# Second layer's experts over four, two and two batches, with the last norm in two passes per batch

**Profiler page.** The page is one execution under the profiler, slowest core; times in us unless marked ns, Lnnn a source line. Parts: engine busy times, 40 slices in busy tenths (PEclk is TensorE's granted clock), DMA queues, the critical chain, the costliest instruction groups (busy, mean ns, idle before and its releaser), DMA issues.

```text
span 713.4 us, 12911 instructions
## 1 busy us (share of the span) xinstructions
PE 636.6 (89%) x4686; PEld 446.7 (63%) x4686; DVE 469.8 (66%) x1003; ACT 427.8 (60%) x992; POOL 245.8 (34%) x203
## 2 busy tenths in 40 slices
PE   3988898888888899799999999999989969999994
PEld 2434555655567676655667687777656656777773
DVE  5979999999998698753477656564476852114113
ACT  2677989989896377322246476666578733433331
POOL 1048888888797243100011112111134530000000
PEclk9989999999999799989999999999989989999998
DMA  7032323323320190000000000000000000000000
GB/s 244 0 102 91 115 82 100 112 82 104 97 81 2 66 429 7 2 0 1 1 1 1 1 1 2 1 1 1 1 1 2 2 2 0 1 1 16 1 0 16
DMA packets 14641, 31.59 MB, mean 44 GB/s; under 512 B 2307, under 2 KB 5235, under 8 KB 13939
## 3 DMA queue, kind: packets, MB, share of 16 engines
q1 hardware_dynamic: 14579, 30.77, 12.9%
HBM read 29.98 MB, written 0.79 MB: 43 GB/s over the span
## 4 chain that ended last, share of the span: by engine, by line
PE 56%; DVE 14%; issue 13%; ACT 13%; POOL 3%; DMA 1%; POOLq 0%; DVEq 0%; SPq 0%; ACTq 0%
PE ps L1723 47%; ACT ps L1530 4%; ACT w_f L1541 3%; DVE arena L864 3%; PE ps L1817 3%; ACT arena L1530 2%; PE ps L1975 1%; PE ps L2248 1%; ACT arena L1541 1%; DVE ps L857 1%; PE ps L2128 1%; DVE w_f L813 1%; PE ps L2129 1%; DVE arena L1248 1%; POOL rstd L1322 1%
## 5 line engine op out<-in xcount | busy, mean ns | idle before, releaser
L1723 PEld LDWEIGHTS ps<-w_f,arena 128*128 128x128 f32 (+2 forms) x1064 | 109.9, 172 | 45.5 <-issue 36.1
L1723 PE MATMUL ps<-w_f,arena 128*128 128x128 f32 (+2 forms) x1064 | 117.6, 278 | 3.4 <-DVE arena L1260 1.5
L864 DVE TENSOR_TENSOR_SCAN arena<-ps,w_f 128x1024 f32<-128x1024 f32 x48 | 107.6, 2271 | 1.0 <-issue 0.7
L1579 ACT ACTIVATE arena<-ps 128x512 f32<-128x512 f32 (+4 forms) x140 | 66.5, 504 | 47.9 <-PE ps L1723 18.9
L1716 ACT ACTIVATE arena<-ps,cols 128x512 f32<-128x512 f32 x64 | 43.6, 686 | 64.3 <-PE ps L1723 64.3
L1817 PE MATMUL ps<-consts,arena 128*128 128x128 f32 x384 | 56.4, 278 | 25.5 <-ACT w_f L1541 14.6
L1723 PE MATMUL ps<-arena 77*32 77x128 f32 (+7 forms) x808 | 72.0, 345 | 2.5 <-ACT arena L1465 1.1
L1087 DVE SCALAR_TENSOR_TENSOR arena<-ps,arena 128x128 f32<-128x128 f32 x64 | 18.0, 344 | 81.1 <-PE ps L1723 81.1
L1817 PEld LDWEIGHTS ps<-consts,arena 128*128 128x128 f32 x384 | 42.6, 141 | 44.6 <-ACT w_f L1541 21.1
L1336 POOL TENSOR_TENSOR w_f<-arena,w_f 128x1024 f32<-128x1024 f32 x24 | 58.0, 2447 | 27.9 <-DVE arena L813 27.0
L1723 PE MATMUL ps<-x_kv_input_t,w_f 128*128 128x512 f32 x128 | 67.1, 609 | 0.3 <-DVE small L1272 0.3
(11 more groups left out here) (284 smaller groups left out, 1235.7 us busy)
## 6 DMA issues: line engine op xcount, KB each, us to landing
w_f<-b_c_rows SPq DMA_DIRECT2D x48, 256.0 KB, 3.2
w_f<-in_w_f SPq DMA_DIRECT2D x1, 4548.0 KB
arena<-b_c_rows SPq DMA_DIRECT2D x16, 256.0 KB, 3.6
w_f<-in_w_f SPq DMA_DIRECT2D x1, 3072.0 KB, 10.4
rows<-in_rows SPq DMA_DIRECT2D x1, 1216.0 KB, 9.5
w_m<-in_w_m SPq DMA_DIRECT2D x1, 1088.0 KB, 6.6
w_m<-in_w_x SPq DMA_DIRECT2D x1, 1024.0 KB, 13.4
residual<-in_x SPq DMA_DIRECT2D x1, 512.0 KB, 4.0
```

The source lines that it names most:

```text
L864: dve.tensor_tensor_scan(HB[n % RING].rearrange("p c n -> p (c n)")[:, way], decay[:, way], added[:, way], 0.0, ALU.mult, ALU.add).then_in ...
L1579: act.activation(dst, src, func, **k).then_inc(*L_["act"].did(step, n))
L1723: return pe.matmul(out_, lhs, rhs, start=start, stop=stop, **k)
```

**Timings so far.**

| | before |
|---|---|
| median of 3 runs | 713.81 us (713.01 to 714.86) |
| profiled execution: time, span | 715.21 us, 713.4 us |
| mean granted clock of TensorE | 0.97 |
| PE busy | 636.6 us (89%) |
| DVE busy | 469.8 us (66%) |
| ACT busy | 427.8 us (60%) |
| POOL busy | 245.8 us (34%) |

**Reference program.**

```python
probs = softmax(xa @ gate_w + gate_b)                    # [tokens, 8]
y = sum(probs[..., e:e+1] * (relu(xa @ w1[e] + b1[e]) @ w2[e] + b2[e]) for e in range(8))   # w1: 128x512, w2: 512x128
out = x + layernorm(xa + y) * ln2_g + ln2_b
```

**Change tried.** The second layer's experts run over three parts, of batches 0 to 3, 4 and 5, and 6 and 7, instead of two halves; the hidden products, relus and accumulations of the last two parts are over two batches. Each part has its own power and its own store. The norm's end becomes, per batch, `(XA - mean) * ln2_g`, which doesn't wait for the power, and then `that * rstd + X`.

```diff
@@ -603,27 +603,27 @@
         def units(n):
             return [(h, e, c) for h in range(2) for e in range(E0) for c in range(n)]
 
-        def moe_steps(name, n, ahead, first, act_unit, second, half):
-
-            us = units(n)
-            hidden = [("hg",) + u for u in us]
+        F1_PARTS = [range(0, 4), range(4, 6), range(6, 8)]
+        f1_units = [(p, e, c) for p in range(len(F1_PARTS)) for e in range(E1) for c in range(4)]
+
+        def before(p, e):
+
+            return divmod(p * E1 + e - 1, E1)
+
+        def moe_steps(name, ahead, first, second, half):
+
+            hidden = [("hg",) + u for u in f1_units]
             pe = list(first["pe"]) + hidden[:ahead]
             dv = list(first["dve"])
-            for i, u in enumerate(us):
+            for i, (p, e, c) in enumerate(f1_units):
                 pe += hidden[i + ahead:i + ahead + 1]
-                pe.append(("y",) + u[:2] if u[2] == n - 1 else ("yp",) + u)
+                pe.append(("y", p, e) if c == 3 else ("yp", p, e, c))
                 pe += second["pe"].get(i, [])
-            a = [k for i, u in enumerate(us) for k in second["act"].get(i, []) + [(act_unit,) + u]]
-            prev = None
-            for u in us:
-                if u[2] == n - 1:
-                    if prev is not None:
-                        dv.append(("acc",) + prev)
-                        if prev[1] == E0 - 1:
-                            dv += [(k, 0) for k in half]
-                    prev = u[:2]
-            dv.append(("acc",) + prev)
-            dv += [(k, 1) for k in half]
+            a = [k for i, u in enumerate(f1_units) for k in second["act"].get(i, []) + [("relu",) + u]]
+            for p in range(len(F1_PARTS)):
+                for e in range(E1):
+                    dv.append(("acc", p, e))
+                dv += [(k, p) for k in half]
             return {"pe": Steps(sem(f"pe_{name}"), pe),
                     "act": Steps(sem(f"act_{name}"), list(first["act"]) + a),
                     "dve": Steps(sem(f"dve_{name}"), dv),
...
@@ -645,11 +645,11 @@
         G1_TURNS = [("f", 0), ("f", 1)] + [("wo", b) for b in range(4)] + [("tail", 0)] + [
             ("wo", b) for b in range(4, B)] + [("tail", 1)]
 
-        f1 = moe_steps("f1", 4, 3, {
+        f1 = moe_steps("f1", 3, {
             "pe": [], "act": [("gexp",)],
             "dve": [(k,) for k in ("gmx", "gsub", "gsum", "grz", "prob", "b", "b2")],
-            "pool": [("rstd", 0), ("rstd", 1)]}, "relu", {"pe": {1: [("pt",)], 2: [("b2",)]}, "act": {5: [("pt",)]}},
-            ("stats", "mv", "var", "xn", "g", "fin"))
+            "pool": [("rstd", p) for p in range(len(F1_PARTS))]}, {"pe": {1: [("pt",)], 2: [("b2",)]}, "act": {5: [("pt",)]}},
+            ("stats", "mv", "var", "g", "fin"))
 
         def overlapped(e, functions):
 
...
@@ -714,10 +714,11 @@
             sp.dma_start(WF0[:, :], w_f0).then_inc(ld_f0, 16)
             sp.dma_start(WX1, w_x1).then_inc(ld_x1, 16)
             sp.dma_start(WF1[:, :], w_f1).then_inc(ld_w2, 16)
-            for h in range(2):
-                sp.wait_ge(*f1["dve"].at("fin", h))
-                sp.dma_start(out[4 * h:4 * h + 4].rearrange("b t c -> t b c"), FIN[:, 4 * h:4 * h + 4, :]).then_inc(stored, 16)
-            sp.wait_ge(stored, 32)
+            for p, bs in enumerate(F1_PARTS):
+                own = slice(bs[0], bs[-1] + 1)
+                sp.wait_ge(*f1["dve"].at("fin", p))
+                sp.dma_start(out[own].rearrange("b t c -> t b c"), FIN[:, own, :]).then_inc(stored, 16)
+            sp.wait_ge(stored, 16 * len(F1_PARTS))
 
 
         @block.vector
...
@@ -1294,24 +1268,43 @@
                .then_inc(*S.did("b2"))
             dve.wait_ge(*S.at("b2"))
 
-            def finish(h):
-
-                dve.wait_ge(*S.at("acc", h, E0 - 1))
-                stats_all(S, XA, 128, "stats", "mv", "var", h)
-                dve.wait_ge(*F["pool"].at("rstd", h))
-                norm_all(S, XA, XA, 128, "xn", h)
-                xa, x_ = (t[:, 4 * h:4 * h + 4, :] for t in (XA, X))
-                dve.wait_ge(*S.at("xn", h))
-                dve.tensor_tensor(xa, xa, row("ln2_g").unsqueeze(1).to_broadcast([T, 4, D]), ALU.mult)\
-                   .then_inc(*S.did("g", h))
-                dve.wait_ge(*S.at("g", h))
-                dve.tensor_tensor(FIN[:, 4 * h:4 * h + 4, :], xa, x_, ALU.add).then_inc(*S.did("fin", h))
-
-            f1_step = moe_units(f1, 4, XA, finish)
-            for k in range(len(units(4))):
-                f1_step("unit", k)
-            f1_step("end", 0)
-            finish(1)
+            def acc(p, e):
+
+                dve.wait_ge(*P.at("y", p, e))
+                if (p, e) != (0, 0):
+                    dve.wait_ge(*S.at("acc", *before(p, e)))
+                for j, b in enumerate(F1_PARTS[p]):
+                    i = dve.scalar_tensor_tensor(XA[:, b, :], PS[:, 6 + e % 2, j * D:(j + 1) * D],
+                                                 PROB[:, b, e:e + 1], XA[:, b, :], ALU.mult, ALU.add)
+                i.then_inc(*S.did("acc", p, e))
+
+            def finish(p):
+
+                bs = F1_PARTS[p]
+                own = slice(bs[0], bs[-1] + 1)
+                dve.wait_ge(*S.at("acc", p, E1 - 1))
+                for b in bs:
+                    i = dve.bn_stats(ST6[:, b, :], XA[:, b, :])
+                i.then_inc(*S.did("stats", p))
+                dve.wait_ge(*S.at("stats", p))
+                for b in bs:
+                    i = dve.bn_aggr(MV[:, b, :], ST6[:, b, :])
+                i.then_inc(*S.did("mv", p))
+                dve.wait_ge(*S.at("mv", p))
+                dve.tensor_scalar(RS[:, own], MV[:, own, 1], EPS, None, ALU.add).then_inc(*S.did("var", p))
+                for b in bs:
+                    i = dve.scalar_tensor_tensor(XA[:, b, :], XA[:, b, :], MV[:, b, 0:1], row("ln2_g"), ALU.subtract, ALU.mult)
+                i.then_inc(*S.did("g", p))
+                dve.wait_ge(*S.at("g", p))
+                dve.wait_ge(*F["pool"].at("rstd", p))
+                for b in bs:
+                    i = dve.scalar_tensor_tensor(FIN[:, b, :], XA[:, b, :], RS[:, b:b + 1], X[:, b, :], ALU.mult, ALU.add)
+                i.then_inc(*S.did("fin", p))
+
+            for p in range(len(F1_PARTS)):
+                for e in range(E1):
+                    acc(p, e)
+                finish(p)
 
 
         @block.gpsimd
...
@@ -1430,8 +1423,8 @@
             pool.wait_ge(folded, 1)
             overlapped("pool", {"a1": a1_step, "x1": x1_step, "g1": g1_step})
             S = f1["pool"]
-            for h in range(2):
-                rsqrt_all(S, f1["dve"].at("var", h), 128, "rstd", slice(4 * h, 4 * h + 4), h)
+            for p, bs in enumerate(F1_PARTS):
+                rsqrt_all(S, f1["dve"].at("var", p), 128, "rstd", slice(bs[0], bs[-1] + 1), p)
 
 
         @block.scalar
...
@@ -1704,17 +1697,18 @@
             S, P = f1["act"], f1["pe"]
             act.wait_ge(*f1["dve"].at("gsub"))
             act.activation(SMALL[:, 0, :, :], SMALL[:, 0, :, :], ACT.Exp).then_inc(*S.did("gexp"))
-            for k, (h, e, c) in enumerate(units(4)):
+            for k, (p, e, c) in enumerate(f1_units):
+                n = T * len(F1_PARTS[p])
                 if k == 5:
                     act.wait_ge(*P.at("pt"))
                     act.activation(PROBT[0:E1, :, :].rearrange("p b t -> p (b t)"), bank(4, 2)[0:E1, :], ACT.Copy)\
                        .then_inc(*S.did("pt"))
-                act.wait_ge(*P.at("hg", h, e, c))
+                act.wait_ge(*P.at("hg", p, e, c))
                 if k >= 4:
-                    ub = units(4)[k - 4]
-                    act.wait_ge(*P.at("y" if ub[2] == 3 else "yp", *(ub[:2] if ub[2] == 3 else ub)))
-                act.activation(ACTB[:, k % 4, :], bank(k % 4), ACT.Relu, bias=B1[:, e, c:c + 1])\
-                   .then_inc(*S.did("relu", h, e, c))
+                    p_, e_, c_ = f1_units[k - 4]
+                    act.wait_ge(*(P.at("y", p_, e_) if c_ == 3 else P.at("yp", p_, e_, c_)))
+                act.activation(ACTB[:, k % 4, 0:n], bank(k % 4)[:, 0:n], ACT.Relu, bias=B1[:, e, c:c + 1])\
+                   .then_inc(*S.did("relu", p, e, c))
 
 
         @block.tensor
...
@@ -2186,7 +2146,16 @@
                     ins.then_inc(*S.did("out", b))
 
 
-            hidden1 = moe_hidden(f1, 4, G1, XAT1.rearrange("p b t -> p (b t)"))
+            xat = XAT1.rearrange("p b t -> p (b t)")
+
+            def hidden1(k):
+
+                p, e, c = f1_units[k]
+                bs = F1_PARTS[p]
+                if k >= 4:
+                    pe.wait_ge(*f1["act"].at("relu", *f1_units[k - 4]))
+                mm(bank(k % 4)[:, 0:T * len(bs)], G1[:, e, c * 128:(c + 1) * 128], xat[:, T * bs[0]:T * (bs[-1] + 1)])\
+                    .then_inc(*f1["pe"].did("hg", p, e, c))
 
             def g1_step(step, n):
                 S, A, DV, W = g1["pe"], g1["act"], g1["dve"], g1["pool"]
...
@@ -2293,10 +2262,23 @@
 
```

(19 more changed lines are left out.)

**After the run.** About level: a run takes 0.4% less time than it did.

| | before | after |
|---|---|---|
| median | 713.97 us (713.0 to 715.49, 8 runs) | 711.47 us (709.73 to 713.08, 8 runs) |
| ratio of after to before, 95% interval | | 0.996, 0.9945 to 0.9975 |
| profiled execution: time, span | 715.21 us, 713.4 us | 712.19 us, 710.4 us |
| mean granted clock of TensorE | 0.97 | 0.97 |
| PE busy, MATMUL records | 636.6 us, 4686 | 637.4 us, 4750 |

Faster by 2.5 us, some 0.4%. Timed again later, unaltered, the changed kernel took 711.14 us against 714.83 (ratio 0.995, 0.9932 to 0.9969), 3.7 us less. Neither interval reaches 1.

What follows compares the result with a forecast made beforehand. TensorE was taken to bound the kernel where the change acts, with the whole gain behind its last matmul: 3.35 us from the norm and 0.1 from the store, less 0.4 for TensorE, net 3.0, so 710.8 us, range 709.7 to 712.5.

Steps and rivals of the forecast that it cites:

- VectorE's tail: Norm behind TensorE's last matmul, up to the store's issue: 6.37 us before, 3.0 forecast, so 3.35 us fall away.
- the spread of four: Norm's tail: four operations in 1.13 us, one alone 0.344, pitch 0.26; used to size the operations for two batches.
- The sum of 3.0 us: Last norm's operations over two batches, with 0.2 us between them, up to the store's issue.
- The power beside the first pass: Last norm: power over 128x2 takes 0.70 us, with the subtraction and gain (two operations, 0.61 us) running beside it.
- The store: End of the kernel: the last store carries half the bytes, counted as 0.1 us gained.
- TensorE's price: Second layer's experts: 64 more matmul instructions, 5 to 12 ns for each new unit with its waits, 0.4 us in all.
- No wait on VectorE between the parts: Between parts: VectorE's norm of four batches and next accumulation take 5.6 us; TensorE needs that bank after 7.0 us.
- The way to the other side: Expert units: 256 columns don't hide weights or waits, 60 ns more per new unit, 714.3 us; slower given 0.05.

**Why the prediction was right, and which terms were off.**

The main cause of the measured gain is the shorter run of work behind TensorE's last matmul. From the last accumulation's start to the end of the span it took 9.05 us before and 5.38 after, 3.67 less, and the expert stage gave back 0.16 us. The gain splits as follows: with two halves kept and only the norm in two passes, the tail fell by 1.26 us (713.07 us timed against 714.58); with the parts of four, two and two and the old norm it fell by 2.88 (712.93 against 714.58). With two batches left the norm's new form is worth only 0.79 more (3.67 less 2.88), because all its passes are half as long.

- **The time.** 710.8 us was forecast, 3.0 us less; 711.47 was measured, 2.5 less, and 3.7 less in a second timing. The traces and the executions at like clocks say 3.5. The mechanism and the order of the terms held, but the sizes were off: the terms added up to 3.05 us (3.35 for VectorE's tail, 0.1 for the store, less 0.4 for TensorE), and the same three measured 3.21, 0.46 and 0.16, which is 3.51. The tail's term was 0.14 too high, the other two together 0.60 too low. That the forecast came nearer to the first timing than the right terms would have is luck: that timing fell 1 us short of what the traces show.
- **VectorE's tail.** 3.35 us were to fall away up to the store's issue; 3.21 did (6.37 to 3.16). The sizes of the operations came out as read from the spread of four: 0.61, 0.49, 0.25 and 0.17 us, against 0.61, 0.48, 0.23 and 0.17. The sum of 3.0 us came out as 3.16: 0.06 more in the operations (half of that in the power, 0.73 for 0.70) and 0.10 more in the gaps between them. Most of the latter is one gap: VectorE starts the last pass 0.10 us after the power's end (707.44 to 707.54), where before it was 0.03 (708.09 to 708.12).
- **The power beside the first pass.** It took 0.73 us beside VectorE's pass and 0.69 with that pass moved behind it. Moving both passes behind the power made the stretch to the store's issue 0.56 us longer, so this overlap is real, and the power is 0.04 longer beside the pass. The Trainium skill (GPSIMD Engine Reference, Specifications) says that GpSimd shares SBUF interfaces with VectorE, with contention under VectorE instructions that have two SBUF inputs; the pass is of that kind, and the trace is in keeping with it, at 0.04 us for this small operation; that the interfaces are the cause isn't shown.
- **The store.** The gain from storing half the bytes was put at 0.1 us; this term was mis-sized, and no row stood behind it. The time behind the issue fell by 0.46 us (2.68 to 2.22), and the landing itself from 2.3 us for 256 KB to 1.8 for 128 KB.
- **TensorE's price.** 0.4 us were counted for 64 more matmul instructions in 64 units of half width; this term was mis-sized too. The stage grew by 0.16 us (112.02 us in both traces with two halves, 112.18 in all four with parts of four, two and two), 2.5 ns for each added instruction, where about 4 ns for each piece and more for a unit's waits were reckoned. (The 0.111 us of a small product in that reckoning isn't 3.73 / 32, which is 0.117; it comes out when the 0.28 us that one alone takes are set apart, (3.73 - 0.28) / 31.) The Trainium skill (TensorE: Matmul & The Clock Gate, "Wait — 56ns, not 53.3ns?") puts a fixed cost of about 2.5 ns on every matmul at the upper clock, and the trace agrees with that number. No wait of TensorE came with the units: the hidden products of 256 columns still hide their weights, and the relu (0.47 us for 256 columns) keeps up with a unit of 0.88.
- **No wait on VectorE between the parts.** The norm of four batches with the next accumulation was put at 5.6 us against 7.0 us of room, and took 5.5 against 7.3. That this comparison is the right one was shown by breaking it: with parts of four, three and one batch the norm with the next accumulation takes about 4.3 us and the room shrinks to about 3.6 (eight units of 0.445), and TensorE waited 0.73 us. The tail was then 1.21 us shorter still, yet the trace gained nothing on the whole change.
- **The way to the other side**, 60 ns for each new unit and a time of 714.3 us, did not occur: 0.16 us over 64 units are 2.5 ns for each. With four parts of two batches the same tail came at 711.69 us, and TensorE's work in front of it grew by some 0.66 us in the trace, of which 0.43 are two waits for ScalarE at the start.

**What to carry to other kernels.**

When the last stage ends in a chain on one engine that nothing covers, cut only the last pieces of the work in front of it: the chain shrinks with the piece, and the engine that bounds the stage paid 2.5 ns here for each added instruction. Cutting the first pieces too (four parts of two batches) left the tail as it was and cost more. The limit is the follow-up work of the piece before: it must end before the bounding engine has used up its free buffers, and a smaller new piece uses them up sooner (after 7.3 us with two batches, after about 3.6 with one). Put what doesn't need the result of a slow small operation beside that operation; that was worth more here than having one pass fewer (0.56 us against 0.26).

**What the runs showed of the hardware that was not expected.**

- The landing of a store falls with its size even where it is small: 2.3 us for 256 KB, 2.1 for 192, 1.8 for 128 and 1.5 for 64 KB, about 0.27 us for each 64 KB on a fixed part of some 1.2 us (worked out from these four).
- GpSimd's power over a few columns grows by about 0.15 us for each, on a fixed part of some 0.44 (worked out from these four): 0.59 us for 128x1, 0.73 for 128x2, 0.89 for 128x3, 1.05 for 128x4, each beside a pass of VectorE.
- TensorE's granted clock between 286 and 320 us and near 585 us differs between executions of the same code: the six hidden products in front of the stage took 4.41 us in the profiles of before and after, with a granted clock of 0.68 and 0.65 between 583 and 592 us, and 3.76 us with 0.81 in that of two halves with the new norm. TensorE had waited 3.3 us just ahead of them in all three. Executions of the kernel before with a mean clock of 0.970 took 2.0 us longer than those with 0.977 (715.3 against 713.3, the middle ones), more than half of what this whole change is worth.
- The mean granted clock of a profile also covers the time behind the last matmul, in which the clock falls (0.60 over the last 6.4 us before). By estimate from these windows the shorter tail alone raised the mean by about 0.0025 here, so executions of two kernels with the same mean weren't at like clocks.
